# A convolution block with routed experts: the order of constants, idle products, norms and roots in the first stage

### What is the reference?

```
x + conv(_ln_c(x))                # x: 8 images, 256 channels, 16x16 pixels, float32
_ln_c: (v - mean_c) / sqrt(var_c + 1e-6)     # per pixel, over the 256 channels
conv, on groups of 8 channels:
  row and column means of gx -> w1 -> two sigmoid gates -> group norm      (x1)
  3x3 depthwise taps -> w_pw                                               (x2)
  |rfft2(gx, norm="ortho")|, mean over frequency columns, resized to 16x16 (fmap)
  weights = softmax mix of x1 and x2 + fmap * sum(w_fp) + b_fp
  gx * sigmoid(weights)
t = tokens of x, 2048 x 256
t + experts(_ln_t(t))             # 8 experts, the best 2 per token, 256 -> 1024 -> 256, gelu
```

### What was edited?

Images 2 and 3 come in two transfers in place of one. The constants are laid out anew, so that the identity and the DFT matrix stand first, and come in two transfers: this first part behind image 1, the rest behind image 2. SyncE no longer waits for image 0. 4 idle products stand where 12 stood. VectorE takes image 2's statistics before it waits for the rest of the constants, and norms image 2 ahead of image 3's statistics. ScalarE runs the first gate sigmoids one image later, behind image 7's root.

```diff
-X_ROWS = [(0, 2), (2, 4), (4, 8), (8, 12), (12, 16)]
+X_ROWS = [(0, 2), (2, 4), (4, 6), (6, 8), (8, 12), (12, 16)]
...
-CONST, NCONST = _columns([("ident", P), ("blocks", P), ("resize", H), ("own", CG),
+CONST, NCONST = _columns([("ident", P), ("dft", DC * NMIX), ("blocks", P), ("resize", H), ("own", CG),
                           ("tiles", TCOL), ("before", E * E), ("steps", NBLK), ("token", NBLK), ("rev", E),
-                          ("spare", 1), ("minusrow", 1), ("spread", P), ("dft", DC * NMIX)])
+                          ("spare", 1), ("minusrow", 1), ("spread", P)])
+CST_FIRST = CONST["dft"].stop
...
             for q, (lo, hi) in enumerate(X_ROWS):
                 sp.dma_start(xt[:, lo:hi, :], x_dram[:, lo:hi, :]).then_inc(x_in[q], 16)
-                if q == 0:
-                    sp.dma_start(cst[:, :], const).then_inc(cst_in, 16)
-
-                    sp.wait_ge(x_in[0], 16)
+                if q == 1:
+                    sp.dma_start(cst[:, 0:CST_FIRST], const[:, 0:CST_FIRST]).then_inc(cst_in, 16)
+                if q == 2:
+                    sp.dma_start(cst[:, CST_FIRST:NCONST], const[:, CST_FIRST:NCONST]).then_inc(cst_rest_in, 16)
...
             for b in range(B):
                 if b + 1 < B:
                     deviation_c(b + 1)
+                if b == EARLY_GATES // 2 + 1:
+                    gate_sigmoids(0, slice(0, EARLY_GATES))
                 act.wait_ge(tr_done, b + 1)
...
-                if b == EARLY_GATES // 2:
-                    gate_sigmoids(0, slice(0, EARLY_GATES))
...
-            idle_products(12).then_inc(small_mm, 1)
+            idle_products(4).then_inc(small_mm, 1)
             pe.wait_ge(cst_in, 16)
...
-            dve.wait_ge(cst_in, 16)
+            stats_c(2)
+            dve.wait_ge(cst_rest_in, 16)
             diag(w1d[:, :], par[:, PAR["w1"]]).then_inc(small_ready, 1)
-            stats_c(2)
+            power(0)
+            norm_c(2)
+            power(1)
+            stats_c(3)
             for b in range(2, B):
-                power(2 * (b - 2))
-                if b + 1 < B:
-                    stats_c(b + 1)
-                power(2 * (b - 2) + 1)
-                norm_c(b)
+                if b > 2:
+                    power(2 * (b - 2))
+                    if b + 1 < B:
+                        stats_c(b + 1)
+                    power(2 * (b - 2) + 1)
+                    norm_c(b)
```

More of the change, by code:

```diff
@@ L248, in build @@
         cst_in = sem("cst_in")
+        cst_rest_in = sem("cst_rest_in")
         c16_in = sem("c16_in")
```

### Where does the old version spend its time?

How to read it: one execution, slowest core, us unless ns; L and a number is a source line. 1 busy time by engine, 2 the same in 40 slices (tenths; PEclk the granted TensorE clock), 3 DMA queues, 4 the chain that set the end, 5 groups by cost and what they waited for, 6 DMA issues and landing times.

```text
span 341.7 us, 8716 instructions
## 1 busy us (share of the span) xinstructions
PE 305.1 (89%) x3066; PEld 231.2 (68%) x3066; DVE 249.4 (73%) x596; ACT 182.0 (53%) x509; POOL 153.3 (45%) x162
## 2 busy tenths in 40 slices
PE   8999899999610788999999999999999999999960
PEld 8777633567410386888888888888888888877730
DVE  3896978669899689979797978888756564665430
ACT  3547487616723355676767676666534445354310
POOL 2233542347520630665655554665455453635331
PEclk9999999999965699999999999999999999999995
DMA  7500000002379383788787878784353433333210
GB/s 215 171 3 1 2 0 1 0 31 88 115 238 287 87 269 109 213 207 215 199 198 196 204 196 197 195 206 79 67 87 62 87 63 69 64 56 64 52 19 2
DMA packets 36202, 39.42 MB, mean 115 GB/s; under 512 B 8416, under 2 KB 32832, under 8 KB 36160
## 3 DMA queue, kind: packets, MB, share of 16 engines
q1 hardware_dynamic: 29184, 29.56, 29.2%
q0 software_dynamic: 6976, 9.31, 16.1%
HBM read 29.74 MB, written 9.11 MB: 114 GB/s over the span
## 4 chain that ended last, share of the span: by engine, by line
PE 67%; DVE 14%; DMA 10%; issue 3%; ACT 2%; POOLq 0%; POOL 0%; SPq 0%; ACTq 0%
PE ps L912 15%; PE ps L897 8%; PE ps L901 8%; PE ps L899 8%; DMA out<-fb,idx 8%; PE ps L913 8%; PE ps L756 5%; PE ps L737 3%; DMA xt<-x_tok 2%; PE ps L851 2%; PE ps L765 2%; PE ps L769 2%; PE ps L772 2%; PE ps L845 2%; PE ps L804 1%
## 5 line engine op out<-in xcount | busy, mean ns | idle before, releaser
L674 ACT ACTIVATE fb<-ps,b1t 128x128 f32<-128x128 f32 (+7 forms) x312 | 82.0, 376 | 83.6 <-issue 80.8
L912 PE MATMUL ps<-wt,fb 128*128 x312 | 117.0, 379 | 0.0
L897 PE MATMUL ps<-fb,wt 128*128 128x128 f16 (+7 forms) x624 | 114.3, 214 | 2.7 <-DVE fb L1357 2.7
L901 PE MATMUL ps<-fb,wt 128*128 128x128 f16 (+7 forms) x624 | 114.3, 214 | 0.9 <-issue 0.9
L899 PE MATMUL ps<-fb,wt 128*128 128x128 f16 (+7 forms) x624 | 114.3, 214 | 0.0
L530 POOL DMA_INDIRECT out<-fb,idx x39 | 62.6, 1604 | 96.4 <-DVE s2c L1400 62.6
L913 PE MATMUL ps<-wt,fb 128*128 x312 | 85.0, 272 | 0.0
L897 PEld LDWEIGHTS ps<-fb,wt 128*128 x624 | 61.0, 98 | 33.6 <-issue 3.8
L899 PEld LDWEIGHTS ps<-fb,wt 128*128 x624 | 60.4, 98 | 3.3
L520 POOL DMA_INDIRECT fb<-xn_rows,idx x39 | 49.2, 1261 | 26.3 <-DVE idx L1335 12.8
L901 PEld LDWEIGHTS ps<-fb,wt 128*128 x624 | 60.4, 98 | 0.4 <-issue 0.4
(11 more groups left out here) (209 smaller groups left out, 397.1 us busy)
## 6 DMA issues: line engine op xcount, KB each, us to landing
wt<-w SPq DMA_DIRECT2D x32, 512.0 KB
b2t<-b SPq DMA_DIRECT2D x39, 128.0 KB
out<-xt SPq DMA_DIRECT2D x8, 256.0 KB, 2.1
xn_rows<-wt SPq DMA_DIRECT2D x8, 256.0 KB, 3.3
xt<-x_tok SPq DMA_DIRECT2D x3, 512.0 KB, 6.9
b1t<-params SPq DMA_DIRECT2D x39, 4.0 KB
fb<-xn_rows,idx POOLq DMA_INDIRECT x39
out<-fb,idx POOLq DMA_INDIRECT x39
```

The costliest lines, as they stand in the source:

```text
L674: a = nc.scalar.activation(hid[:, s, f * P:f * P + ROWS[n]], h_ps(s)[:, f * P:f * P + ROWS[n]], ACT.Gelu_apprx_tanh, bias=b1t[:, n % NBIAS ...
L897: pe.matmul(dst, hi, xT[:, s, c * P:c * P + rows], start=(c == 0 and f % 4 == 0), stop=False, skip_group_check=True)
L901: m = pe.matmul(dst, lo, xT[:, s, c * P:c * P + rows], start=False, stop=(c == DC - 1), skip_group_check=True)
L912: pe.matmul(y_ps(s), hhi[:, s, f * P:(f + 1) * P], w, start=(f == 0), stop=False)
```

### What were the times without the change?

| | |
|---|---|
| measured time, median of 3 runs | 341.78 us (341.45 to 342.4) |
| span of the profiled execution | 341.7 us |
| TensorE busy | 305.1 us, 89% |
| VectorE busy | 249.4 us, 73% |
| ScalarE busy | 182.0 us, 53% |
| GpSimd busy | 153.3 us, 45% |
| first 60 us | images to about 40 us, then taps |
| chain that ended last, by engine | PE 67%, DVE 14%, DMA 10%, issue 3%, ACT 2% |

### What was expected?

Up to the taps TensorE was taken to set the pace, waiting for transfers, norms or tables. Gains of 2.1 + 0.2 + 0.85 + 0.45 = 3.6 us, perhaps 0.2 more: 341.8 - 3.8 = 338.0 us, range 336.6 to 339.5.

### Did it help?

The kernel now needs 1.0% less time.

| | before | after |
|---|---|---|
| measured time, median | 341.78 us (341.45 to 342.4) | 338.13 us (338.01 to 339.53) |
| span of the profiled execution | 341.7 us | 337.6 us |
| TensorE busy | 305.1 us | 302.4 us |
| ScalarE busy | 182.0 us | 179.6 us |

The ratio is 0.9896, with a 95% interval of 0.9872 to 0.9920: 3.6 us faster, 2.7 to 4.4. The same two kernels on another chip, where the kernel before took 342.54 us, gave 0.9904 (0.9876 to 0.9931).

The account below looks back on a forecast made before the run.

Parts of the forecast that it names:

- the wait behind image 6: Between images 6 and 7: TensorE's 0.85 us wait for image 7's norm goes with the root in front.
- The waits themselves: Images 6 and 7 to last gate lines: waits of 0.85 us and mostly 0.45 us go; perhaps 0.2 us more.
- the start: Before image 0: 4 idle products end at about 7.4 us, constants land at about 7.1; TensorE starts 2.1 us earlier.
- Image 2's norm moved forward: Before image 2: its norm is ready before TensorE asks, and the 0.23 us of waiting at 15.85 goes.
- What came behind: Taps, maps, routing, experts: one chain starting where this stage ends, so nearly all the gain reaches the end.
- The way to the other side: Experts' stage: TensorE stays at the low clock some 9 us more, costing about 4.5 us; kernel takes 342.5 us.

Follow-up runs that it names:

- the early start alone: Changed kernel with both reorderings, on ScalarE and on VectorE, undone, leaving transfers, split constants and 4 idle products; 342.54 us, ratio 0.9993.

### Why was the prediction right, and which of its terms were not?

The forecast was 338.0 us, in a range of 336.6 to 339.5; the kernel took 338.13. The direction and the wait behind image 6 were read rightly, but that the sum came out to 0.1 us is luck: two of its terms were too large, and a gain of about the same size, the clock, was not in it.

**The main cause** is the move on ScalarE: image 7's root goes ahead of the first gate sigmoids. Alone in the kernel before it makes it 2.9 us faster (339.48 us, ratio 0.9915); with it undone the changed kernel is as slow as the kernel before (0.9991). The 2.9 us are more than the waits that go (1.6 us from image 6 to the last gate lines in its trace). It has two parts:

- The waits themselves. TensorE no longer stands 0.85 us before image 7 nor 0.45 us before the last gate lines. The lead grows from 1.47 us at image 6 to 3.09 at the gate lines, 1.6 us. The forecast put 1.5 us on this, and the trace agrees.
- The clock behind the waits, which the forecast did not have. In the trace of the early start alone the granted clock falls from 1.00 to 0.50 for 3.3 us behind waits of 0.86 and 0.45 us, and the first 12 products of the taps take 7.02 us and not 5.33. Filled with four idle products, the waits keep their length and the kernel before becomes 1.4 us faster (ratio 0.9958), so about 1.4 us of its median is clock (0.8 to 2.1). The mean granted clock of the executions says the same: 0.951 on average in 17 executions of the kernel before on that chip, 0.957 in 12 with the filler. Below 0.950, as in the trace with the fall (0.947), it lay in 23 of all 56 executions of the kernel before and in none of the 57 executions of kernels without these waits or with them filled. The trace of the kernel before happened to be an execution without the fall (1.00 from 38 to 42 us), and nothing in its rows gave the price away; its page alone could not have shown it. The Trainium skill (TensorE: Matmul & The Clock Gate, section "What's actually happening") says that the monitor behind the clock runs freely and does not start with the kernel. By that, the same waits may meet it well or badly from one execution to the next; the runs agree: kernels with the waits and without filler spread over 2.6 to 3.5 us when run ten times or more, against 1.3 to 1.5 us for five of the six runs with the move (five to ten executions each), and 2.2 for the sixth. The spread is the weaker sign: with the filler the kernel before still spreads over 2.4 us.

**Images 0 to 2: the start was worth less than said.** The forecast gave it 2.1 us: image 0 would start at about 7.4 us, behind 4 idle products and with the constants landed at 7.1, and not at 9.5 behind 12. Both ends were off. The constants' first part landed at 7.9 us, and between 7.3 and 8.0 us in seven traces, since transfers are issued right behind it: with these held back until image 0 was in, it landed at 6.3, in one trace. (The Trainium skill, DMA: Bandwidth & Descriptors, section "Queues, rings and completion order", says that completion is not first in, first out per issuing engine, by which the bytes that stand ahead do not alone settle when a transfer lands. The 1.6 us between the two traces fit that; how the rate was divided, no trace here shows.) And the 12 products do not always end at 9.6 us: with filler in its later waits only, which changes nothing here, the kernel before started image 0 at 7.99 us, and the changed kernel with 12 products started it at 8.38. The first trace gives the start 1.58 us; in the times, with the clock kept up in both, the early start is worth the step from 0.9958 to 0.9934, 0.8 us, with intervals that overlap, and with the waits left in it is worth nothing that can be measured (0.9993); there the low mean clock was met in 7 of 12 executions. A few tenths also go outside the span: the time of an execution exceeds its span by 1.9 us in the kernel before on average, and by 2.2 us in the start alone; why, no trace shows.

**Image 2's norm moved forward was no gain.** The forecast credited it with the 0.23 us wait before image 2. That wait went without it: with VectorE's old order put back image 2 still started 6.05 us behind image 0, with no wait. It was also not a fixed 0.23 us: the two other traces with the old start have none and 0.52 us. Put forward, the norm holds up the add of squares that image 1 needs and image 3's statistics behind it, and TensorE waits 0.31 us for image 3. Undone, image 3 comes 0.45 us sooner after image 0. In the time this is too small to be seen.

**What came behind did carry the lead through**, as forecast: 3.27 us at the close of the taps, 3.29 at the ranking of the experts. The way to the other side, the low clock before the experts, took 0.5 us in this trace: the clock rose 5.2 us behind the first of the 16 filler products that stand ahead of the experts, where it rose 4.1 us behind it before, and the experts' part did not lengthen.

In sum, with approximate parts read from ratios on different chips: 1.4 us of clock, 0.8 us of start and 1.0 us between the start with filled waits (0.9934) and the changed kernel (0.9904) make 3.2 of the 3.3 to 3.6 us. Only the first is clear of its interval; the other two are each about as large as theirs. The forecast had 2.3 us for the start with image 2, and 1.5 us for images 6 and 7 with nothing for the clock. What stays open: only one trace shows the fall itself, and the mean clock of an execution also moves with how late it rises before the experts (0.951 to 0.961 without these waits), so 23 of 56 is no exact count of falls. Which executions fall, and why, no run shows. A wait of the same length in the trace with ScalarE's order undone (0.86 us) was not followed by one, and that kernel's time was still that of the kernel before.

### What carries over to other kernels?

A short wait of TensorE can cost more than its length: here waits of 1.3 us together went, and the kernel became 2.9 us faster. Where the times of a kernel spread over 3 us and one trace shows a clean clock, put a few idle products into the last waits before a long stretch of products and time that: it separates the clock from the wait, and it is cheap. The mean granted clock of each execution, laid beside its time, shows the same before any new kernel is built. Look first for a table reload that stands between a root and the norm that waits for it; a norm moved ahead of its need can hold up the next one (0.45 us here).

### What did the runs show of the hardware?

- The granted clock fell to 0.50 for 3.3 us behind waits of 0.86 and 0.45 us in a stretch where TensorE was otherwise busy (4.55 of the last 5.00 us), once in three traces with these waits open; in this stretch none of the other traces shows it.
- Before the experts, with TensorE idle for most of 13 us, the clock was low in every trace and rose between 2.5 and 5.4 us behind the first of the 16 filler products; the first expert tile moved by up to 1.3 us with it. This part differs between executions of one kernel: two traces of the changed kernel have 5.2 and 2.5 us.
- The first ten idle products took between 3.88 and 4.64 us, though the granted clock reads 1.00 throughout; by what, the traces do not say.
- A change of table on ScalarE took 1.28 us each time. The Trainium skill (ScalarE: Activation LUTs, section "What ACT_TABLE_LOAD costs") gives 1283 ns for the load and about 1380 ns for a drain with it. The load agrees, and no drain is seen in the kernel before: the root's table load starts at 31.38 us, right where the sigmoid ends, and the root at 32.67, right where the load ends.

```profile
30.84 0.53 ACT L559 ACTIVATE wt<-ps,par 128x320 f32<-128x320 f32 x1
31.38 1.28 ACT L552 ACT_TABLE_LOAD   x1
32.67 0.30 ACT L552 ACTIVATE dev<-mv,eps 128x2 f32<-128x2 f32 x1
```
